# Splitting the 125-partition transfers of a four-layer graph network in two

### What does this kernel compute?

```python
edge_index = jnp.stack([src, dst])
h = jnp.maximum(_layernorm(x, axis=-1), 0.0)
x = x + _L0_gnn_ref(h, ..., src, dst)          # graph convolution, top-2 mixture of 64 experts, batch norm
h = jnp.maximum(_layernorm(x, axis=-1), 0.0)
x = x + _L1_gnn_ref(h, src, dst, ...)          # mean over neighbours and a self product
h = jnp.maximum(_layernorm(x, axis=-1), 0.0)
x = x + _L2_gnn_ref(h, edge_index, ...)        # normalized convolution, then a linear layer
h = jnp.maximum(_layernorm(x, axis=-1), 0.0)
x = x + _L3_gnn_ref(h, node_vec1, src, dst, edge_attr_4, edge_attr_8, ...)   # tensor product per edge
```

```python
m = jax.ops.segment_sum(h[src], dst, num_segments=n)
```

### Which lines change?

Two constants are added, and every large transfer over all 125 partitions becomes two, one over partitions 0 to 111 and one over partitions 112 to 124 (112 to 123 in the shifted copy of `dst`, which has 124). Each of the two raises the same semaphore by 16, so every wait on it now counts by 32. No buffer, no arithmetic and no order of the phases changes.

```diff
+MOST = 112
+SPREAD = (slice(0, MOST), slice(MOST, P))
...
-                sp.dma_start(ids[1], dst.rearrange("(p c) -> p c", c=EC)).then_inc(s_ids[1], 16)
+                for of in SPREAD:
+                    sp.dma_start(ids[1][of, :], dst.rearrange("(p c) -> p c", c=EC)[of, :]).then_inc(s_ids[1], 16)
...
-                sp.dma_start(net.x[:, :, :], a["x"].rearrange("(t p) d -> p t d", p=P)).then_inc(s_x, 16)
+                for of in SPREAD:
+                    sp.dma_start(net.x[of, :, :], a["x"].rearrange("(t p) d -> p t d", p=P)[of, :, :]).then_inc(s_x, 16)
...
-                    sp.dma_start(outb[CLEAR * P * g:CLEAR * P * (g + 1), :].rearrange("(p r) d -> p (r d)", p=P),
-                                 zero[:, :]).then_inc(s_clear, 16)
+                    for of in SPREAD:
+                        sp.dma_start(outb[CLEAR * P * g:CLEAR * P * (g + 1), :].rearrange("(p r) d -> p (r d)", p=P)[of, :],
+                                     zero[of, :]).then_inc(s_clear, 16)
...
-                act.wait_ge(s_ids[1], 64)
+                act.wait_ge(s_ids[1], 96)
...
-                    sp.dma_start(tiles_of(table, STORE * g), out[g % 2][:, :, :]).then_inc(s_stored[g % 2], 16)
+                    for of in SPREAD:
+                        sp.dma_start(tiles_of(table, STORE * g)[of], out[g % 2][of, :, :]).then_inc(s_stored[g % 2], 16)
...
-                        sp.dma_start(tiles_of(rows_to[0], STORE * g),
-                                     rows_to[1][:, STORE * g:STORE * (g + 1), :]).then_inc(s_kept, 16)
-                    sp.wait_ge(s_kept, 16 * (T // STORE))
+                        for of in SPREAD:
+                            sp.dma_start(tiles_of(rows_to[0], STORE * g)[of],
+                                         rows_to[1][of, STORE * g:STORE * (g + 1), :]).then_inc(s_kept, 16)
+                    sp.wait_ge(s_kept, 32 * (T // STORE))
...
-                        sp.dma_start(tiles_of(store[0], STORE * g), store[1][b][:, :, :]).then_inc(s_stored[b], 16)
+                        for of in SPREAD:
+                            sp.dma_start(tiles_of(store[0], STORE * g)[of], store[1][b][of, :, :]).then_inc(s_stored[b], 16)
...
-                eng.dma_start(got[g % R][k][:, :, :], tiles_of(outb, k * T + STORE * g)).then_inc(s_got[g % R][k], 16)
+                for of in SPREAD:
+                    eng.dma_start(got[g % R][k][of], tiles_of(outb, k * T + STORE * g)[of]).then_inc(s_got[g % R][k], 16)
...
-                            dve.wait_ge(s_got[g % R][k], 16 * (g // R) + 16)
+                            dve.wait_ge(s_got[g % R][k], 32 * (g // R) + 32)
```

More of the change, by code:

```diff
@@ L322, in _ @@
                 dst, tail = a["dst"], (P - 1) * EC
-                sp.dma_start(ids[1], dst.rearrange("(p c) -> p c", c=EC)).then_inc(s_ids[1], 16)
-                sp.dma_start(next_dst[0:P - 1, :],
-                             dst[1:tail + 1].rearrange("(p c) -> p c", c=EC)).then_inc(s_ids[1], 16)
+                for of in SPREAD:
+                    sp.dma_start(ids[1][of, :], dst.rearrange("(p c) -> p c", c=EC)[of, :]).then_inc(s_ids[1], 16)
+                for of in (slice(0, MOST), slice(MOST, P - 1)):
+                    sp.dma_start(next_dst[of, :],
+                                 dst[1:tail + 1].rearrange("(p c) -> p c", c=EC)[of, :]).then_inc(s_ids[1], 16)
                 sp.dma_start(next_dst[P - 1:P, 0:EC - 1], dst[tail + 1:E].unsqueeze(0)).then_inc(s_ids[1], 16)
                 sp.dma_start(next_dst[P - 1:P, EC - 1:EC], dst[E - 1:E].unsqueeze(0)).then_inc(s_ids[1], 16)
-                sp.dma_start(ids[0], a["src"].rearrange("(p c) -> p c", c=EC)).then_inc(s_ids[0], 16)
-                sp.dma_start(net.x[:, :, :], a["x"].rearrange("(t p) d -> p t d", p=P)).then_inc(s_x, 16)
+                for of in SPREAD:
+                    sp.dma_start(ids[0][of, :], a["src"].rearrange("(p c) -> p c", c=EC)[of, :]).then_inc(s_ids[0], 16)
+                for of in SPREAD:
+                    sp.dma_start(net.x[of, :, :], a["x"].rearrange("(t p) d -> p t d", p=P)[of, :, :]).then_inc(s_x, 16)
                 sp.dma_start(b2[:, :], a["L0_gnn_b2"][:, :]).then_inc(s_b2, 16)
@@ L338, in _ @@
                     sp.dma_start(net.b2_parts[k], b2_parts[k][:, :]).then_inc(s_clear, 16)
-                sp.wait_ge(s_clear, 16 * (2 * T // CLEAR) + 48)
-                sp.wait_ge(s_x, 16)
+                sp.wait_ge(s_clear, 32 * (2 * T // CLEAR) + 48)
+                sp.wait_ge(s_x, 32)
             @block.scalar
             def _(act):
-                act.wait_ge(s_ids[1], 64)
+                act.wait_ge(s_ids[1], 96)
                 for to, of, rows in ((net.edges, a["edge_index"], 192), (net.attr, a["edge_attr"], 192)):
@@ L358, in _ @@
                 step(dve.tensor_scalar(bounds[:, :], net.iota_i[0:P, 0:T], float(P), float(P), ALU.mult, ALU.add))
-                dve.wait_ge(s_ids[1], 64)
+                dve.wait_ge(s_ids[1], 96)
                 dve.tensor_copy(next_f, next_dst)
@@ L399, in _ @@
                 split_parts(Chain(dve, s_b2_split), dve, [part[:, :] for part in b2_parts], b2[:, :])
-                dve.wait_ge(s_ids[0], 16)
+                dve.wait_ge(s_ids[0], 32)
                 split_node(step, dve, ids[0], tiles, lanes, whole)
@@ L925, in _ @@
                     sp.wait_ge(s_emitted, STORE * g + STORE)
-                    sp.dma_start(tiles_of(table, STORE * g), out[g % 2][:, :, :]).then_inc(s_stored[g % 2], 16)
+                    for of in SPREAD:
+                        sp.dma_start(tiles_of(table, STORE * g)[of], out[g % 2][of, :, :]).then_inc(s_stored[g % 2], 16)
                 for b in (0, 1):
-                    sp.wait_ge(s_stored[b], 16 * (T // STORE // 2))
+                    sp.wait_ge(s_stored[b], 32 * (T // STORE // 2))
             @block.gpsimd
@@ L968, in emit @@
                     if t >= RING and t % STORE == 0:
-                        act.wait_ge(s_stored[t // STORE % 2], 16 * (t // RING))
+                        act.wait_ge(s_stored[t // STORE % 2], 32 * (t // RING))
                     if t >= RING and init:
@@ L1115, in body @@
                     if store and b % STORE == 0 and not is_zero(turn):
-                        dve.wait_ge(s_stored[b // STORE], 16 * turn)
+                        dve.wait_ge(s_stored[b // STORE], 32 * turn)
                     step = Chain(dve, s_step, t * steps)
```

### Where does the old version spend its time?

The page is one execution under the profiler, slowest core; times in us unless marked ns, Lnnn a source line. Parts: engine busy times, 40 slices in busy tenths (PEclk is TensorE's granted clock), DMA queues, the critical chain, the costliest instruction groups (busy, mean ns, idle before and its releaser), DMA issues. The chain is left out here.

```text
span 6222.9 us, 94542 instructions
## 1 busy us (share of the span) xinstructions
PE 5287.1 (85%) x22327; PEld 3472.6 (56%) x22327; DVE 3828.5 (62%) x11568; ACT 1918.2 (31%) x5997; POOL 3825.9 (61%) x3961
## 2 busy tenths in 40 slices
PE   3689999895699994699999978998887799999998
PEld 2554444444488883444444444444333677777777
DVE  8745666556611114555555554555554799999997
ACT  0132222222022220422221242221000766666664
POOL 0157777770266651377777746777776377777771
PEclk9988888875799996888888877777565899999998
DMA  3145555552399982255555544554334366666664
GB/s 150 37 132 146 147 146 149 146 137 59 121 319 318 318 291 86 84 148 146 148 148 144 150 94 137 148 146 135 105 106 90 103 187 188 187 188 187 190 187 92
DMA packets 632253, 955.04 MB, mean 153 GB/s; under 512 B 203781, under 2 KB 472147, under 8 KB 631066
## 3 DMA queue, kind: packets, MB, share of 16 engines
q0 software_dynamic: 180864, 480.03, 28.2%
q1 hardware_dynamic: 444479, 458.06, 23.9%
q10 hardware_dynamic: 6460, 12.03, 0.6%
HBM read 772.58 MB, written 182.80 MB: 154 GB/s over the span
## 5 line engine op out<-in xcount | busy, mean ns | idle before, releaser
L688 POOL DMA_INDIRECT agg_msg<-table,agg_idx x2496 | 2362.0, 946 | 839.7 <-issue 677.5
L798 PE MATMUL bank<-agg_msg,agg_hot 128*125 128x256 f32 (+1 forms) x4992 | 1944.9, 506 | 299.5 <-DMA agg_msg<-table,agg_idx 179.4
L798 PEld LDWEIGHTS bank<-agg_msg,agg_hot 128*125 128x125 f32 x4992 | 979.5, 230 | 1246.8 <-DVE agg_hot L705 695.4
L717 DVE TENSOR_TENSOR acc<-acc,bank 125x256 f32 x2496 | 1050.3, 421 | 1005.3 <-PE bank L798 970.4
L1643 POOL DMA_INDIRECT tp_src<-table,tp_idx x832 | 920.5, 1106 | 294.8 <-issue 254.1
L1657 ACT ACTIVATE tp_hots<-tp_hot,tp_weight 128x125 f32<-128x125 f32 x2496 | 814.0, 390 | 391.3 <-PE bank L1672 362.5
L705 DVE TENSOR_SCALAR agg_hot<-iota_i,dst_w 128x126 f32<-128x126 f32 x2496 | 763.7, 306 | 0.0
L1672 PEld LDWEIGHTS bank<-tp_msg,tp_hots 128*125 128x125 f32 x4992 | 680.3, 189 | 47.7
L1672 PE MATMUL bank<-tp_msg,tp_hots 128*125 128x128 f32 x4992 | 685.0, 274 | 0.0
L826 ACT ACTIVATE agg_made<-bank,agg_made 128x128 f32<-128x128 f32 x786 | 289.0, 368 | 1256.8 <-PE bank L781 1255.2
L1668 PE MATMUL bank<-tp_msg,tp_hot 128*125 128x256 f32 x1664 | 558.5, 418 | 133.5 <-DVE tp_msg L1701 132.3
(11 more groups left out here) (286 smaller groups left out, 5519.4 us busy)
## 6 DMA issues: line engine op xcount, KB each, us to landing
tp_weight<-edge_rows SPq DMA_DIRECT2D x832, 130.0 KB, 2.3
edge_rows<-agg_made SPq DMA_DIRECT2D x262, 390.0 KB, 3.4
acc<-in_L_w_laid_dram SPq DMA_DIRECT2D x162, 512.0 KB
acc<-in_L_gnn_w_dram SPq DMA_DIRECT2D x162, 512.0 KB
agg_msg<-table,agg_idx POOLq DMA_INDIRECT x2496, 2.8
table<-tab_out SPq DMA_DIRECT2D x40, 625.0 KB
tp_src<-table,tp_idx POOLq DMA_INDIRECT x832
expert_rows<-prep_zero SPq DMA_DIRECT2D x5, 2500.0 KB
```

Source lines behind the costliest of these rows:

```text
L688: pool.indirect_dma_start(out=msg[PER * g + r][:, 0:D], out_offset=None, in_=table[:, :], in_offset=bass.IndirectOffsetOnAxis(ap=idx[g][:, ...
L717: dve.tensor_tensor(row, row, bank[0:P, 0:D], ALU.add).then_inc(s_add, 1)
L798: pe.matmul(net.bank[w % BANKS][0:P, 0:sums], hot[w % HOTS][:, 0:P], msg[w][:, :], start=True, stop=True).then_inc(s_sum, 1)
```

### What were the times without the change?

| | |
|---|---|
| median of 3 runs | 6222.15 us (6221.89 to 6232.34) |
| the profiled execution, first to last instruction (its span) | 6222.9 us; no other time of that execution is recorded |
| busy share of the span | PE 85%, PEld 56%, DVE 62%, ACT 31%, POOL 61% |
| moved by DMA | 955.04 MB, mean 153 GB/s |
| of that, queue q1 (issued by SP and ACT) | 458.06 MB, 23.9% of the 16 engines' time |
| mean granted TensorE clock | 0.850 of full speed |

### What was expected?

Transfers of 125 partitions were taken to use about five of 16 DMA engines, with waits on the path. Gains of 62 + 15.2 + 1.5 + 3 + 6.4 = 88.1 us gave 6134 us, range 6118 to 6168.

### Did it help?

Faster: a run takes 1.3% less time than it did.

| | before | after |
|---|---|---|
| median, in one series | 6224.18 us (6221.89 to 6232.34, 4 runs) | 6143.6 us (6138.26 to 6154.06, 4 runs) |
| ratio, 95% interval | | 0.9871 [0.9857, 0.9885] |
| span of the profiled execution | 6222.9 us | 6138.8 us (its own time 6140.47) |

The change makes the kernel 1.3% faster; the prediction had 6134 us within 6118 to 6168. A second series, on another chip, gave 0.9865 [0.9848, 0.9881].

What follows compares the result with a forecast made beforehand.

Steps and rivals of the forecast that it cites:

- About five engines for 125 partitions: All transfers of 125 partitions: they go at the pace of about five of 16 engines, share 0.31 to 0.34.
- The rate after the split: Split transfers, mainly `take`'s loads: 305 GB/s taken from `ffn`, with bounds of 184 and 356 GB/s.
- take: Stage `take`, 115.2 us from first issue to batch norm: faster loads leave DVE later by little; gain 62 us.
- Ends of stages: Waits for last stores in four table stages and `node4`: 4.4 us per end afterwards; gain 15.2 us together.
- route: End of `route`: the store lands before DVE's last tile, cutting DVE's idling; gain 1.5 us, between 0 and 2.19.
- prepare: Phase `prepare`: DVE's waits for `dst` and `b2` go, on its line to the phase's end; gain 6.4 us.
- Stalls: Inside table stages and `node4`: ACT's 2.2 us and DVE's 1.7 us of buffer waits go; gain 3 us.
- What it adds: SP and ACT queues: some 85 more issues at 0.25 us, costed at nothing beyond the ends of stages.
- The sum: Whole kernel: gains total 88.1 us, taking the span from 6222.9 to 6134.8 us and the median to 6134 us.
- half the spread: Rival for all split transfers: sixteen engines used, but 1 KiB pieces only at 184 GB/s; 6167 us, chance 0.16.
- no spread: Two rivals: engine count doesn't set the pace; small pieces cost up to 6257 us, or nothing, 6222; chance 0.03 each.

### Why was the prediction right, and where it was not?

**About five engines for 125 partitions.** Right, by the shares of 0.27, 0.34 and 0.61 for 124, 125 and 100 partitions, and by 1.12 after the change.

**The rate after the split.** This step failed in its size. It took 305 GB/s from `ffn`, "since it is nearest in kind", and behind it stood the sentence that per busy engine the two are alike, 22 and 21 GB/s. For 112 and 13 partitions that is not so: 13.9. The rate was 249 GB/s, between the ends that the prediction kept (184 and 356). Put into its own working for **take**, 2.3 + 12.8 MB / 249 GB/s = 53.7, then 2.07 and 2.65 us: 58.4 us. Measured were 62.0: DVE's last pair of groups began 55.3 us after the first issue, and both its groups, 4.04 us, came behind that. The loads stayed the later of the two, where the prediction had DVE later "by little", and DVE's wait for them fell to 25.2 us and not under 15. The gain was 53.2 us, 8.8 less than the term. What the step lacked: it priced loads of 112 partitions by a row of 128, and the rate went with the partitions. With 351 GB/s, as the 128 partitions gave it, `take` was bound by DVE just as the working had it: in the second run of that kernel the first update starts 6.5 us after the first issue (6.5 in the working), the updates take 39.8 us (41.3), and the batch norm follows 1.2 us later (3.4), 47.6 us in all beside 51.2.

**Ends of stages.** 4.4 us each were forecast. From the first issue on they were 0.83 us, which the two issues of a pair take, and 3.1 us of waiting: 3.9 us. The four tails fell from 30.2 to 12.4 + 4 x 0.83 = 15.7, by 14.5 us, and `node4`'s by 3.0: 17.5 instead of 15.2. Of the tails of the tables and the stalls within them, 14.5 + 2.2, the four table stages show 14.1 us together, 349.0 to 334.9. In the eleven other traces with these stores split they last 332.3 to 334.1 us, and 349.2 in the one that splits `take` alone. The 2.6 us that `agg1` and `agg2` were longer are scatter: together they last 2128.6 to 2135.6 us in the traces, whichever the kernel.

**`route`**: 1.9 us by DVE's idle time, 1.5 forecast. **prepare**: 6.5 and 6.4, with both of DVE's waits gone as said. **Stalls**: the waits for `table<-tab_out` and `out_dram<-out` are gone; ahead of `tab_out` and `out` only PE is left.

**What it adds.** In the traces SP and ACT issue 89 transfers more (2170 beside 2081). Their price shows only at the ends of stages, 0.83 us for the last pair. The clearing of `outb` runs at 320 GB/s and brings nothing beyond DVE's two waits, as forecast.

**Not in the prediction.** `node4` gained 9.5 us, some 6 more than was forecast for its store and stalls, and most of that is not the change's. In this stage the granted clock is 0.50 (1.2 GHz) at first and later 1.00 (2.4 GHz); PE is busy 5.00 of 5 us around the rise. How long it stays at 0.50 differs between executions of the same code. Here are 50 us from about the start of `node4`: before, after, the change again and the second run with 128 partitions, whose `node4` is the changed one too.

```profile
6130.00:6180.00 50.00, 44.92 (x289) 43.97 (x289) 30.21 (x70) 23.70 (x105) 0.00 (x0) 0.69 0.15 49
6055.00:6105.00 50.00, 45.09 (x341) 43.78 (x341) 35.13 (x83) 27.62 (x123) 0.00 (x0) 0.80 0.22 63
6048.00:6098.00 50.00, 45.71 (x389) 44.22 (x390) 39.71 (x95) 31.18 (x140) 0.00 (x0) 0.90 0.24 69
6038.00:6088.00 50.00, 45.38 (x234) 44.99 (x235) 25.20 (x56) 19.58 (x87) 0.00 (x0) 0.56 0.14 40
```

By the trace's records the clock was at 0.50 for 30.7, 20.5, 10.2 and 44.4 us, and the stage lasted 93.2, 83.7, 78.7 and 95.9 us. In the three with split stores a microsecond at the lower level costs about half a microsecond: (95.9 - 78.7) / (44.4 - 10.2) = 0.50, and 83.7 lies on that line. An estimate for split stores with the 30.7 us of before is then 78.7 + 0.5 x 20.5 = 89 us, so some 4 us of the 9.5 are the change's, near the forecast, and some 5 the clock's. `ffn` (3.1 us faster) and `tp` (1.6 slower) run the same code. `ffn` lasts 687.0 us in the trace before and 682.8 to 684.6 in all thirteen others, also where only `take`, which comes behind it, is split (683.5); `tp` lasts 1197.7 to 1201.9. Both are scatter.

**The sum.** 88.1 us were forecast and 84.1 seen between the spans. By stage the change's own part is 6.5 + 14.1 + 1.8 + 53.2 + some 4 = some 80 us, as in the medians of the first series (80.6; 85.1 in the second); so nearly all that the forecast had too much is the 8.8 us of `take`. That the two spans came within 4 us of it is partly luck: the clock in `node4` and the scatter of `ffn` gave 8 us that are not the change's, `agg1`, `agg2` and `tp` took 4. Of the rivals, half the spread had `take` at 77.4 us and 184 GB/s, and put it down to pieces of 1 KiB, which came at 351; no spread needed a share that stays at 0.34. Both fell. But the first was right in its kind: 16 engines in use, and a rate below `ffn`'s. The 249 GB/s lie about halfway between its 184 and the 305 of the forecast.

### What carries over to other kernels?

Read the DMA share beside the rate. A share that stands at about k/16 in every load and store of one shape says, as here, that the shape takes k engines; change the partition count then, not the number of transfers (124 and 1 was slower than 125). Where a few rows more can be read without harm, load 128 partitions in one transfer; a split of 112 and 13 gave only part of it, 249 beside 351 GB/s. And price the load by a row of the very shape, or keep both bounds: a rate per busy engine from 128 partitions did not hold for 112.

### What did the runs show of the hardware that was not expected?

With all 16 engines marked busy (share 1.10 to 1.13) the same loads ran at 351 GB/s for 128 partitions, 301 falling to 218 for 112, 202 and 191 for 64, and 230 to 256 for two pieces. A share of 1 does not say that the transfer runs at the core's rate. In the stretches where the share was low, each engine moved more: 20 to 22 GB/s with 4, 5 or 10 engines, beside 11 to 17 in loads of `take` with all 16 and fewer than 128 partitions.

`node4`, the same code on the same shapes, lasted 78.7 to 95.9 us in twelve traces, by how long the granted clock stayed at 0.50 (10.2 to 44.4 us).
